# One step of a transformer layer on one NeuronCore: the light path's first product in sixteen short pieces, and the routing sums as separate items

## The chip, the cores and the metric

The kernel runs on one core of a Trainium2 chip. Its time is device time in microseconds, from the start of the program to its end. The hardware profiler gives, for one execution, when each instruction ran on each engine: TensorE (PE, with its weight loads as PEld), VectorE (DVE), ScalarE (ACT), GpSimd (POOL) and SyncE (SP), whose work here is to start DMA transfers. A lower time is better, and the result must agree with the reference.

## The reference

For 4 sequences of 1024 tokens with 256 features, the layer computes

```
xn = layernorm(x)
out = x + attention(xn) + ffn(xn)
attention: qkv = xn @ W_qkv + b_qkv, 16 heads; softmax(q k^T * scale + causal mask) @ v; @ W_out + b_out
ffn:       light = gelu(rms_norm(xn, g_l) @ w1_l + b1_l) @ w2_l + b2_l          # all tokens, hidden width 128
           s = xn . routing_token
           50 times: a = c - eps * logsumexp((s + b) / eps);  b = -relu(s + a)
           scores = exp((s + a + b) / eps); the 256 best tokens of each sequence are chosen
           heavy = gelu(rms_norm(xn_chosen, g_h) @ w1_h + b1_h) @ w2_h + b2_h   # hidden width 1024
           light + heavy at the chosen rows
```

The change touches `rms_norm(xn) @ w1_l` (the light path's first product, 256 features to 128 hidden units for 4096 tokens) and the sums over partitions in the 50 iterations and in the search for the 256th best score.

## The kernel before

There are three stages. The **front** (to about 145 us in the profile) normalises the tokens, multiplies by W_qkv, and begins attention. The **middle** is attention in 16 steps, each step 4 heads' worth of 1024 x 1024 causal scores. The **end** (from about 597 us) multiplies by W_out, adds the light path's second product, and runs the heavy path for the chosen tokens.

A step f of the middle has these kinds of work, which appear as items:

- `TP`, `P1`, `SPLIT`, `LQK`, `STORE`, `LOAD`: preparation. q and k are fetched (LQK), turned on DVE (TP, line 1253), cut into three bfloat16 pieces (P1 on ACT, SPLIT on POOL), stored, and loaded again as matmul operands.
- `C`: scores for the row maxima. TensorE computes them in bfloat16 (line 1034) into two PSUM areas `psM`, used in turn, and DVE takes the maximum of each row (line 1268, one custom instruction and a read of its accumulator for each block of up to 1024 columns). There are 24 such items in a step. They run one step ahead of the exponentials.
- `MXT`, `MAX`, `MW`, `LM`: the maxima are turned (DVE line 1281), cut in three, stored to DRAM (SP line 708) and loaded back as three more rows of the operand (SP line 715). The first scores of a step for the exponential wait for that.
- `E`: the scores again, now with the maximum subtracted within the product (TensorE line 1076), into a ring of three PSUM banks `psE`, and the exponential on ACT (line 904). 38 items in a step.
- `CAUSAL`: POOL sets the part above the diagonal to zero (line 1747). `PV`: probabilities times v in float32 (TensorE line 1094), 12 items in a step; the result is turned and divided on DVE (`OT` line 1291, `OREC` line 1296) and scaled on POOL (`SA`), and SP stores it (line 742).
- `R` and `S`: one of 50 routing iterations, one of 17 search rounds. Each has a short chain over ACT, DVE and POOL. On DVE a routing iteration is a transpose (line 1301) and a sum (line 1303) that waits for it; a search round is a sum, a transpose and a sum (lines 1308, 1310, 1312), each waiting for the one before.
- `L`: the light path's first product, 8 items of 512 tokens (TensorE line 1041, 4 float32 passes each), in the PSUM areas of `C`; DVE copies each result over its own input `xrT` (line 1356). ACT applies the gelu at the beginning of the end stage (line 933).
- `KEY`, `TIES`, `SLOTS`, `HOT`, `N`, `G`: when the 50 iterations and the search are done and the last C item is through, DVE and TensorE number the chosen tokens, and POOL gathers their rows. `XC` and `CX` load and prepare the first inputs of the end stage.

**What sets the order.** The function `schedule()` writes one list of items for each engine before the kernel is built. It holds estimates of how long each item takes (the tables `TENSOR`, `VECTOR`, ...), keeps a clock for each engine, and places, again and again, the ready item with the earliest due time. The due times are multiples of `STEP`, for example

```
        if kind == "C":
            return STEP * (x[1] - 1.61 + (NU * x[2] + x[3]) / (4 * NU))
        if kind == "E":
            return STEP * (x[1] + x[2] / NE)
```

On the chip each engine then runs its list strictly in order, and semaphores make it wait for what it needs. So a change to the tables or chains moves items everywhere, also kinds that the change does not name.

## Time and profile before

| | |
|---|---|
| three timed runs | 704.91, 706.35, 706.52 us; median 706.35 |
| profiled execution, first to last instruction | 705.6 us |
| PE busy / DVE busy / ACT busy / POOL busy | 660.3 / 563.1 / 392.4 / 380.6 us |
| middle stage until the last C item is through (147 to 554.2 us) | DVE busy 390.19 of 407.20 us |
| from there to the first product of the end stage (554.2 to 597.3 us) | 43.1 us |
| end stage (597.3 to 705.6 us) | 108.3 us |

The profiled execution's own time is known only as its span, 705.6 us, which leaves 0.75 us to the median of the timed runs.

How to read it: a busy time is the sum of the records of an engine. For TensorE a record runs from a matmul's start to its modelled end and matmuls overlap, so the distance from one start to the next tells more than the length of a record. DVE instructions overlap a little too: the next may start some 0.07 to 0.09 us before the record of the one before ends. In a timeline, `x4` after a row means that four instructions are merged in it, and a bracket gives how long the engine stood idle before and what ended that.

### The profile page before, as it was taken

The numbers are of one execution on the slowest core, as the hardware profiler recorded it, in microseconds if no ns is written. First come the engines' busy times: TensorE is split into PE (matmuls) and PEld (weight loads), VectorE is DVE, ScalarE is ACT, GpSimd is POOL, SyncE is SP. The second block draws the span as 40 slices with busy tenths as digits, with TensorE's granted clock in tenths as the row PEclk, the third lists the DMA queues.
The fourth block names the chain that finished last, engine by engine and source line by source line (L and its number), as shares of the span: only waits on it lengthen the run. The fifth ranks groups of instructions, "written<-read, shape, count | busy, mean of one in ns | idle before, by whom it ended". The sixth has DMA issues, their size and how long they took to land. (4 is left out here: it accounts for less than half of the span.)

```text
span 705.6 us, 12334 instructions
## 1 busy us (share of the span) xinstructions
PE 660.3 (94%) x3923; PEld 291.7 (41%) x3923; DVE 563.1 (80%) x1587; ACT 392.4 (56%) x876; POOL 380.6 (54%) x774
## 2 busy tenths in 40 slices
PE   4995999899999999989999999999999999999995
PEld 2552555333333333323323333333333434678675
DVE  4853888899999999999999999999999595563211
ACT  2331322387877777728858868777776565230210
POOL 4663550358858657657886755554543274431603
PEclk9997999899999999979999999999999999999999
DMA  8675999769786676795999648458484261956512
GB/s 274 195 183 159 230 237 235 173 134 153 136 140 138 90 139 103 97 145 94 164 152 150 122 87 120 74 54 118 79 159 35 42 123 34 207 107 163 106 60 30
DMA packets 259776, 92.48 MB, mean 131 GB/s; under 512 B 229808, under 2 KB 245328, under 8 KB 256592
## 3 DMA queue, kind: packets, MB, share of 16 engines
q1 hardware_dynamic: 258176, 89.60, 65.9%
q0 software_dynamic: 1536, 2.10, 1.7%
q8 instruction: 31, 0.51, 0.3%
q14 instruction: 33, 0.27, 0.2%
HBM read 56.65 MB, written 35.01 MB: 130 GB/s over the span
## 5 line engine op out<-in xcount | busy, mean ns | idle before, releaser
L1268 DVE CUSTOM_DVE_ANT_0 ps<-ps,maskrow 128x640 f32<-128x640 f32 (+7 forms) x512 | 375.3, 779 | 27.6 <-PE ps L1034 26.0
L904 ACT ACTIVATE strips<-ps 128x512 f32<-128x512 f32 (+1 forms) x608 | 313.0, 577 | 111.0 <-PE ps L1076 88.7
L1034 PE MATMUL ps<-QTk,QTq 96*128 96x512 bf16 (+3 forms) x768 | 190.5, 337 | 22.6 <-DVE mx L1268 15.4
L1076 PE MATMUL ps<-QTq,QTk 99*128 99x512 bf16 (+3 forms) x768 | 185.4, 331 | 1.5 <-DMA QTq<-m_d 0.6
L1094 PE MATMUL ps<-strips,vext 128*32 128x512 f32 (+3 forms) x1536 | 162.0, 497 | 0.9 <-DVE oT L1291 0.4
L1034 PEld LDWEIGHTS ps<-QTk,QTq 96*128 96x128 bf16 x768 | 53.7, 98 | 170.9 <-DVE mx L1268 137.2
L1076 PEld LDWEIGHTS ps<-QTq,QTk 99*128 99x128 bf16 x768 | 68.4, 98 | 88.3 <-ACT strips L904 40.2
L1747 POOL TENSOR_SCALAR_AFFINE_SELECT strips<-strips 128x512 f32<-128x512 f32 x128 | 79.4, 636 | 41.6 <-ACT strips L904 41.2
L994 PE MATMUL ps<-shared,xrT 128*128 128x384 f32 (+1 forms) x256 | 94.9, 503 | 0.1
L1268 DVE DVE_READ_ACCUMULATOR2_ANT mx<- 128x1 f32 x512 | 72.3, 141 | 0.0
L1640 POOL TENSOR_TENSOR r<-qkT,pieces 128x1024 f32<-128x1024 f32 x16 | 34.1, 2132 | 50.2 <-ACT pieces L883 41.9
L994 PEld LDWEIGHTS ps<-shared,xrT 128*128 128x128 f32 x256 | 47.3, 196 | 26.6 <-issue 2.7
L1094 PEld LDWEIGHTS ps<-strips,vext 128*32 128x32 f32 x1536 | 31.3, 108 | 63.7 <-issue 50.2
L875 ACT ACTIVATE xrT<-ps 128x256 f32<-128x256 f32 x32 | 12.2, 380 | 60.2 <-PE ps L979 60.2
L1487 DVE TENSOR_TENSOR QTk<-ps,QTq 128x256 f32<-128x256 f32 x32 | 13.2, 422 | 34.1 <-PE ps L1141 34.1
L1665 POOL TENSOR_TENSOR pmo<-oT,rden 128x256 f32<-128x256 f32 x32 | 19.9, 621 | 38.0 <-DVE rden L1296 37.9
L1762 POOL TENSOR_TENSOR QTq<-QTq,shared 128x1024 f32<-128x1024 f32 x8 | 18.8, 2356 | 36.5 <-DMA QTq<-in_L_attn_inputs 36.3
L1644 POOL TENSOR_TENSOR pieces<-r,pieces 128x1024 bf16<-128x1024 f32 x16 | 34.1, 2130 | 1.3
L1730 POOL TENSOR_SCALAR route<-lns,rm 128x1 f32<-128x1 f32 x50 | 13.1, 261 | 37.4 <-ACT lns L913 31.2
L883 ACT ACTIVATE pieces<-qkT 128x1024 bf16<-128x1024 f32 x16 | 17.0, 1064 | 22.3 <-DVE qkT L1253 22.3
L1169 PE MATMUL ps<-QTk,w1h 128*128 128x512 f32 x64 | 28.3, 595 | 0.9 <-ACT QTk L939 0.9
L1809 POOL DMA_INDIRECT out<-vext,idx x8 | 12.6, 1573 | 29.1 <-DVE vext L1535 28.0
(154 smaller groups left out, 668.3 us busy)
## 6 DMA issues: line engine op xcount, KB each, us to landing
pieces_d<-pieces SPq DMA_DIRECT2D x64, 192.0 KB, 3.5
qk<-qkv_d SPq DMA_DIRECT2D x64, 128.0 KB, 3.9
qkv_d<-shared SPq DMA_DIRECT2D x16, 384.0 KB, 4.0
QTq<-pieces_d SPq DMA_DIRECT2D x16, 384.0 KB, 5.1
QTk<-pieces_d SPq DMA_DIRECT2D x16, 384.0 KB, 7.6
QTq<-pieces_d SPq DMA_DIRECT2D x16, 256.0 KB, 5.7
QTk<-pieces_d SPq DMA_DIRECT2D x16, 256.0 KB, 8.3
vext<-qkv_d SPq DMA_DIRECT2D x16, 256.0 KB, 5.8
```

Source lines behind the costliest of these rows:

```text
L904: nc.scalar.activation(dst, src, ACT.Exp, scale=SCALE).then_inc(exp_done, 1)
L994: mm = pe.matmul(psA[u][:, h, 0:n], transposed(t)[:, k, :], w_qkv[:, k, HW * h:HW * h + n], start=(k == 0), stop=(k == KE - 1))
L1034: mm = pe.matmul(psM[:, s, at:at + n], QTq[0:W, f % 3, c * 1024 + qb * P:c * 1024 + (qb + 1) * P], QTk[0:W, f % 3, c * 1024 + k0:c * 1024 ...
L1076: mm = pe.matmul(psE[:, (NE * q + j) % ES, k * n:(k + 1) * n], QTk[0:W + 3, q % 3, c * 1024 + kb * P:c * 1024 + (kb + 1) * P], QTq[0:W + 3 ...
L1094: mm = pe.matmul(psO[32 * c:32 * c + 32, 512 - n:512], vext[:, u, 8 * c + kb, :], strip_at[h, kb][:, c, :], start=(kb == 0), stop=(kb == 4 ...
L1169: mm = pe.matmul(psG[:, m % 2, :], w1h[:, k, c * P:(c + 1) * P], xgT[:, k, h * 512:(h + 1) * 512], start=(k == 0), stop=(k == KE - 1))
L1268: ins = nc.vector.tensor_tensor_reduce(scores, scores, maskrow[:, 1024 - n:1024], 1.0, MASKED, ALU.add, ALU.max, mx[:, f % 2, 8 * c + qb:8 ...
L1640: pool.tensor_tensor(r1[:, :], qkT[:, :], pieces[:, f % 2, 0, :], ALU.subtract).then_inc(piece_done, 1)
L1644: pool.tensor_tensor(pieces[:, f % 2, 2, :], r1[:, :], pieces[:, f % 2, 1, :], ALU.subtract).then_inc(piece_done, 1)
L1665: pool.tensor_tensor(pmo[:, q % 2, 16 * h:16 * h + 16, :], oT[:, h, :, 0:D], rden[:, h, :].unsqueeze(2).to_broadcast([P, 16, D]), ALU.mult ...
L1747: pool.affine_select(out=diag, in_=diag, pattern=[[0, 4], [1, P]], compare_op=ALU.is_ge, fill=0.0, base=0, channel_multiplier=-1).then_inc ...
L1762: pool.tensor_tensor(x_in2[:, u], x_in2[:, u], bias_o[:, 0:1, :].to_broadcast([P, 4, E]), ALU.add).then_inc(c_x, 1)
```

## The change

The light product is cut into 16 items of 256 tokens (`NL = STEPS`). They leave the chains of their own and the two PSUM areas of C, and join the ring of three banks of the exponentials: after the E item number 20 of each step, the ring has one L item. ACT, not DVE, copies the result to `xrT`. `exp_done` and `qk_ps` count the items of the ring, so every wait on them is numbered by the place in the ring. The routing iteration's DVE work becomes two items `R` and `RS`, the search round's three items `S`, `ST1`, `ST2`. The tables get new estimates for all of these.

```
-NL = 8
+NL = STEPS
+LIGHT_AT = 20
+
+def exps_ring():
+    ring = []
+    for q in range(STEPS):
+        for j in range(NE):
+            ring.append(("E", q, j))
+            if j == LIGHT_AT:
+                ring.append(("L", q))
+    return ring
+
+RING = exps_ring()
+RING_AT = {x: n for n, x in enumerate(RING)}
...
-TENSOR = {"ST": 0.25, "L": 1.75, "TIES": 2.5, "SLOTS": 2.1, "N": 0.5}
-VECTOR = {... "R": 0.36, "S": 0.8, "ST": 0.2, "SMAX": 1.2, "L": 0.67, ...}
-SCALAR = {"P1": 1.1, "RX": 0.5, "R": 0.25}
+TENSOR = {"ST": 0.25, "L": 0.88, "TIES": 2.5, "SLOTS": 2.1, "N": 0.5}
+VECTOR = {... "R": 0.13, "RS": 0.11, "S": 0.19, "ST1": 0.2, "ST2": 0.2, "ST": 0.2, "SMAX": 1.2, ...}
+SCALAR = {"P1": 1.1, "L": 0.33, "RX": 0.5, "R": 0.25}
...
-        ("Tensor", "E"): [("E", q, j) for q in range(STEPS) for j in range(NE)],
+        ("Tensor", "E"): list(RING),
-        ("Tensor", "L"): [("L", n) for n in range(NL)],
-        ("Vector", "L"): [("L", n) for n in range(NL)],
-        ("Scalar", "E"): [("E", q, j) for q in range(STEPS) for j in range(NE)],
+        ("Scalar", "E"): list(RING),
-        ("Vector", "R"): [("R", r) for r in range(N_ITERS)],
-        ("Vector", "S"): [("S", r) for r in range(ROUNDS)],
+        ("Vector", "R"): [x for r in range(N_ITERS) for x in (("R", r), ("RS", r))],
+        ("Vector", "S"): [x for r in range(ROUNDS) for x in (("S", r), ("ST1", r), ("ST2", r))],
...
         if kind == "L":
-            return STEP * (STEPS - 0.8 + 0.1 * x[1])
+            before = RING[RING_AT[x] - 1]
+            return STEP * (before[1] + before[2] / NE)
...
+            def light_rows(n):                       # ScalarE
+                at = RING_AT["L", n]
+                act.wait_ge(qk_ps, at + 1)
+                nc.scalar.activation(xrT[:, 0, LW * n:LW * n + LW], psE[:, at % ES, 0:LW], ACT.Copy).then_inc(exp_done, 1)
...
+            def light_products(n):                   # TensorE
+                at = RING_AT["L", n]
+                pe.wait_ge(exp_done, at + 1 - ES)
+                pe.wait_ge(fold_done, N_FOLD - 1)
+                for k in range(KE):
+                    mm = pe.matmul(psE[:, at % ES, 0:LW], w1l[:, k, :], xrT[:, k, LW * n:LW * n + LW],
+                                   start=(k == 0), stop=(k == KE - 1))
+                mm.then_inc(qk_ps, 1)
...
             def hidden(i, u):
-                s, at = place["L", 2 * i + u]
-                act.wait_ge(free[s], at + 1)
+                act.wait_ge(exp_done, RING_AT["L", NL - 1] + 1)
...
             def route_sum(r):
                 dve.wait_ge(re_done, r + 1)
                 nc.vector.transpose(rT[:, :], rsum[:, :].to_broadcast([P, 32])).then_inc(rt_done, 1)
+
+            def route_total(r):
+
                 dve.wait_ge(rt_done, r + 1)
                 nc.vector.tensor_reduce(zsum[:, :], rT[:, :], AX.X, ALU.add).then_inc(zsum_done, 1)
...
-            def light_rows(n):                       # VectorE
-                s, at = place["L", n]
-                dve.wait_ge(full[s], at + 1)
-                nc.vector.tensor_copy(xrT[:, 0, 512 * n:512 * n + 512], psM[:, s, 0:512]).then_inc(free[s], 1)
```

What moves, in three places. `order` rows are instructions in program order; `x4` means four in a row.

TensorE before, in the last step, behind the last C item: `L1076` is E, `L1094` is PV, `L1041` is a light product of 512 tokens, `L1057` is N (the numbers of the chosen tokens).

```order
L1076 MATMUL ps<-QTq,QTk 128x256 x4
L1041 MATMUL ps<-xrT,w1l 128x512 x2
L1057 MATMUL ps<-tokid,qk 128x2 x16
L1076 MATMUL ps<-QTq,QTk 128x128 x4
L1076 MATMUL ps<-QTq,QTk 128x512 x2
L1094 MATMUL ps<-strips,vext 32x512 x4
L1076 MATMUL ps<-QTq,QTk 128x512 x3
L1041 MATMUL ps<-xrT,w1l 128x512 x2
```

TensorE now, at the one light product left in the last step: `L1109` is E, `L1127` is PV, `L1094` is now the light product, `L1079` is N.

```order
L1109 MATMUL ps<-QTq,QTk 128x512 x2
L1127 MATMUL ps<-strips,vext 32x256 x4
L1109 MATMUL ps<-QTq,QTk 128x512
L1094 MATMUL ps<-xrT,w1l 128x256 x2
L1079 MATMUL ps<-tokid,qk 128x2 x16
L1109 MATMUL ps<-QTq,QTk 128x512 x3
L1127 MATMUL ps<-strips,vext 32x128 x4
```

Before, 7 of the 8 long products stand behind the last C item; now 14 of the 16 short ones stand ahead of it, one in each step. Behind the last C item there stood 48 E and 18 PV items before, and there stand 61 and 24 now: E and PV run a quarter of a step later against C. The first E of a step stood behind the C item (c 1, u 2) of the step ahead (one exception: c 2, u 5), and now stands behind (c 2, u 0 to 3).

VectorE before, late in the middle: `L1301` and `L1303` are the transpose and the sum of a routing iteration, `L1268` are row maxima, `L1291` and `L1296` belong to the outputs.

```order
L1268 ISA ps,mx<-ps,maskrow 128x768
L1268 ISA mx 128x1
L1301 STREAM_TRANSPOSE rT<-rsum 128x32
L1303 TENSOR_REDUCE zsum<-rT 128x1
L1268 ISA ps,mx<-ps,maskrow 128x896
L1268 ISA mx 128x1
```

VectorE now, at such a place: `L1336` and `L1341` are the same two, `L1303` are now the row maxima, `L1326` and `L1331` the outputs.

```order
L1303 ISA ps,mx<-ps,maskrow 128x896
L1303 ISA mx 128x1
L1336 STREAM_TRANSPOSE rT<-rsum 128x32
L1303 ISA ps,mx<-ps,maskrow 128x1024
L1303 ISA mx 128x1
L1326 STREAM_TRANSPOSE oT<-ps 128x512
L1341 TENSOR_REDUCE zsum<-rT 128x1
```

Something else now stands between the two in 44 of the 50 iterations; of the 34 pairs in the search rounds, 32 are parted.

SyncE before, towards the end of the middle: `L742` stores an attention output, `L708` and `L715` store and load the row maxima, `L781` loads the result of the routing.

```order
L776 DMA na_d<-route 128x2
L742 DMA sa_d<-pmo 32x32x16 x4
L781 DMA na_all<-na_d 128x4x2
L708 DMA m_d<-mP 32x3x32 x4
L715 DMA QTq<-m_d 3x4096
```

SyncE now: `L762` is the store of the output, `L728` and `L735` those of the maxima.

```order
L796 DMA na_d<-route 128x2
L801 DMA na_all<-na_d 128x4x2
L698 DMA vext<-qkv_d 128x32x16
L762 DMA sa_d<-pmo 32x32x16 x4
L728 DMA m_d<-mP 32x3x32 x4
L735 DMA QTq<-m_d 3x4096
```

The order of the two stores is the same, but the output that this store waits for is now turned on DVE two C items before the end of C, where it was turned 14 items before it. One thing more moved: the preparation of the steps runs ahead. The last `TP` (step 15) stood on DVE in step 10 of the C items and stands now in step 7; in steps 3 to 7 of C there were six preparations and are now nine.

## Rows read from the trace of the kernel before

**Rows 1.** Windows: busy us of each engine in two stretches, count of instructions, clock.

```profile
core 0: us, PE busy (x) PEld busy (x) DVE busy (x) ACT busy (x) POOL busy (x), PEclk, DMA share, GB/s
147.00:554.20 407.20, 394.87 (x2741) 132.40 (x2739) 390.19 (x1135) 301.55 (x705) 258.61 (x568) 0.99 0.71 113
554.20:597.30 43.10, 41.19 (x327) 18.00 (x323) 26.89 (x70) 25.64 (x49) 23.37 (x29) 1.00 0.39 81
```

**Rows 2.** Groups, 147 to 554.2 us: line, operation, count | busy us, mean ns | idle before.

```profile
L1268 DVE CUSTOM_DVE_ANT_0 ps<-ps,maskrow 128x512 f32<-128x512 f32 x449 | 328.4, 780 | 13.3 <-PE ps L1034 11.7
...
L1034 PE MATMUL ps<-QTk,QTq 96*128 96x512 bf16 (+3 forms) x670 | 163.8, 334 | 10.4 <-DVE mx L1268 9.1
...
L1291 DVE STREAM_TRANSPOSE oT<-ps 128x512 f32<-128x512 f32 x29 | 20.6, 711 | 0.7 <-PE ps L1094 0.4
...
L1301 DVE STREAM_TRANSPOSE rT<-rsum 128x32 f32<-128x32 f32 x50 | 10.0, 199 | 0.0
...
L1308 DVE TENSOR_REDUCE counted<-reach 128x3 f32<-128x96 f32 x17 | 4.0, 234 | 0.0
```

**Rows 3.** Timeline of VectorE, two stretches: start us, us, what.

```profile
316.18 0.25 DVE L1308 TENSOR_REDUCE counted<-reach 128x3 f32<-128x96 f32 x1
316.46 0.28 DVE L1310 STREAM_TRANSPOSE countT<-counted 128x96 f32<-128x96 f32 x1
316.78 0.25 DVE L1312 TENSOR_REDUCE count<-countT 128x3 f32<-128x96 f32 x1
316.94 0.96 DVE L1268 CUSTOM_DVE_ANT_0 ps<-ps,maskrow 128x768 f32<-128x768 f32 x1
...
323.10 0.21 DVE L1301 STREAM_TRANSPOSE rT<-rsum 128x32 f32<-128x32 f32 x1
323.34 0.19 DVE L1303 TENSOR_REDUCE zsum<-rT 128x1 f32<-128x32 f32 x1
323.45 0.21 DVE L1281 STREAM_TRANSPOSE mxT<-mx 128x32 f32<-128x32 f32 x1
323.59 0.83 DVE L1268 CUSTOM_DVE_ANT_0 ps<-ps,maskrow 128x640 f32<-128x640 f32 x1
```

**Rows 4.** Timeline of VectorE, the copy of the early light product.

```profile
353.32 0.69 DVE L1356 COPY xrT<-ps 128x512 f32<-128x512 f32 x1
```

**Rows 5.** Timeline of TensorE around the early light product.

```profile
351.40 1.88 PE L1041 MATMUL ps<-xrT,w1l 128*128 128x512 f32 x4
353.12 0.60 PE L1076 MATMUL ps<-QTq,QTk 99*128 99x512 bf16 x2
```

**Rows 6.** The chain that ended last: start us, us, what.

```profile
590.29 0.43 PE ps L1076 x2
590.72 1.72 PE ps L1041 x4
...
592.88 1.00 PE ps L1094 x8
...
597.98 0.86 PE ps L1141 x4
```

**Rows 7.** Timeline of TensorE behind the last C item, its three idle spells.

```profile
562.11 0.38 PE L1076 MATMUL ps<-QTq,QTk 99*128 99x512 bf16 x1 [0.37 <-DMA QTq<-m_d]
...
573.37 1.98 PE L1041 MATMUL ps<-xrT,w1l 128*128 128x512 f32 x4 [0.86 <-DVE xrT L1356]
...
581.36 0.56 PE L1057 MATMUL ps<-tokid,qk 128*128 128x2 bf16 x16 [0.68 <-DVE qk L1417]
```

**Rows 8.** Groups of the whole span: a ScalarE copy of 256 columns; the turned q and k.

```profile
L875 ACT ACTIVATE xrT<-ps 128x256 f32<-128x256 f32 x32 | 12.2, 380 | 60.2 <-PE ps L979 60.2
...
L1253 DVE STREAM_TRANSPOSE qkT<-qk 128x1024 f32<-128x1024 f32 x16 | 19.8, 1240 | 2.9 <-DMA qk<-qkv_d 2.9
```

**Rows 9.** Timeline of SyncE's DMA issues around the end of C.

```profile
539.79 3.17 SPq L742 DMA_DIRECT2D sa_d<-pmo  x4
...
555.56 1.72 SPq L708 DMA_DIRECT2D m_d<-mP  x4
```

68 lines of the change are left out of this document (40 added, 28 removed).

## The prediction

> **What bounds the kernel now.** I read first the windows of busy time, cut where the last C item is through and where the end stage starts. From 147 to 554.2 us DVE is busy 390.19 of 407.20 us, and ACT only 301.55 [rows 1]. TensorE shows 394.87 us there, more than DVE, so the second view must tell which of the two is the limit: the groups of this stretch with their idle times. DVE's C items waited 11.7 us for TensorE in all, TensorE's matmuls for DVE 9.1 us [rows 2]. The records of TensorE overlap, so I price its work by distances between starts. Two E products of 512 columns take 0.43 us, a PV product 1.00, a long light product 1.72 [rows 6], and a C item costs per column what E does. A step has 18,432 columns each of C and E (7.7 us each) and 4,608 columns in 12 PV products (some 9.2 to 9.4), together 25 us; a step lasts some 29 us (14 steps in 407). So DVE sets the pace of the middle, and TensorE has about 4 us free in each step.
>
> The Trainium skill says the same of the busy share ("Perfetto Trace Analysis", Identifying the Most-Contended Engine: for TensorE a high matmul busy share does not show that it is full). By the busy share the light pieces would find no room; that is the first rival below.
>
> Behind the last C item it is the other way round: of the 43.10 us up to the end stage DVE is busy 26.89, TensorE 41.19 [rows 1], and its only idle spells of weight are 0.37, 0.86 and 0.68 us [rows 7]. TensorE's own work sets this stretch, and 7 of the 8 light products stand in it. The end stage (108 us) gets the same instructions as before, so I leave it as it is.
>
> **Part one, DVE's work up to the last C item.** A route transpose starts 0.24 us before the sum that waits for it; a transpose of the same size (line 1281) with nothing waiting for it lets the next start after 0.14 [rows 3]. The split saves 0.10 where something stands between, 44 of 50 times: 4.4 us. In a search round the distances are 0.28 and 0.32 us, then 0.16 [rows 3]; parted, I take the records less the overlap, 0.25 - 0.09 and 0.28 - 0.07, so 0.12 and 0.11 are saved, 17 rounds less two adjacent pairs: 3.7 us. Together 8.1 us, from 50 and 17 instances [rows 2]. The price is latency: the sum now stands behind a C item of up to 1.2 us. The 50 iterations keep their places among the C items, so it costs nothing unless the routing result is late at the end of C.
>
> The Trainium skill speaks against this saving ("VectorE: DVE Perf Modes", The DRAIN you can't avoid: the next operation starts only when the pipeline is empty, and a semaphore between two costs nothing extra). The trace disagrees, 0.14 us against 0.24 for the same size. By that rule the 8.1 us are zero; that is a rival too.
>
> DVE also loses the early light copy, 0.69 us record, 0.6 net [rows 4], and one output transpose that now comes after the end of C, 0.7 [rows 2]. Sum: 8.1 + 0.6 + 0.7 = 9.4 us less work ahead of the end of C, where DVE is the limit.
>
> **Part two, TensorE up to there.** It gains 14 short products. A short product is four passes of 256 columns with as many weight loads as a long one. The trace has this shape in the end stage: four 256-column float32 passes take 0.86 us [rows 6], half of 1.72, so the additional loads are hidden. 14 x 0.86 = 12.1 us more, less the early long one (1.72): +10.4. But 13 E items (0.215 each, 2.8 us) and 6 PV products (4.5 times 512 columns, 4.5 us) now come after the end of C: -7.3. Net +3.1 us into room that was some 50 us over these steps. Can a light piece starve DVE for a moment? The early long one is the best witness: 1.72 us on TensorE [rows 5], and DVE went on without a wait from its copy into the next items. The gaps between C items in TensorE's order are as long as before (at most 2.9 us of other work, both times). Bounds: at best the waits of 11.7 us shrink by 3 as E no longer leads C; at worst each of the 14 holds up a C item by its full 0.86, +12. Nearest to the witness, I take +1.5.
>
> ACT gets 16 copies of 256 columns at 0.38 us [rows 8], 0.4 us in a step in which it has over 7 us idle: nothing. The ring is one bank short for a moment once in a step; nothing either.
>
> The end of C comes 9.4 - 1.5 = 7.9 us earlier; bounds -12.4 and +2.6.
>
> **Part three, between the last C item and the end stage.** Of light products, 7 x 1.72 = 12.0 us go and 2 x 0.86 = 1.7 come: -10.3. The 13 E and 6 PV from part two arrive: +7.3. The three idle spells, 1.9 us, go: the m load (0.37) because more work stands ahead of step 15's first E, the others because DVE's copies no longer hold the PSUM areas. New waits: SyncE's store of an output (3.17 us of issue) now comes just before the store of the maxima (1.72) [rows 9], as its output is turned only two C items before the end. That delays the maxima's way by up to 3 us, but TensorE now has some 15 us of work before it needs them, against 11 before. The one-hot items on DVE and the gathers on POOL keep their length in a stretch that gets shorter, and may hold up N and the last masks. I take 0.7 for all of them (bounds 0 and 5, the latter a late chain of one-hots, N and gathers). Sum: -10.3 + 7.3 - 1.9 + 0.7 = -4.2; bounds -4.9 and +0.1.
>
> **Sum.** -7.9 - 4.2 = -12.1 against the profiled 705.6 us gives 693.5. The timed runs lie 0.75 us above the span (median 706.35), so 694.3. Since both savings rest on DVE being fed as before, I round to 695.
>
> **Rivals.**
> First, TensorE is as full as its busy share says. For it: 394.87 of 407.20. Against: the distances between starts. Then the net +3.1 us lengthens the middle, DVE's savings turn into waits, and only part three is gained: 706.35 + 3.1 - 4.2 = 705.3.
> Second, a semaphore between two DVE instructions costs nothing, the difference in rows 3 is something else. Then 12.1 - 8.1 = 4 us remain: 702.3.
> Third, slower: the preparation that runs ahead. In steps 3 to 7 nine preparations stand where there were six. DVE stops in front of a transpose until the q and k of that step have landed and POOL is through with the one before, and everything behind it on DVE stops too. Before, DVE waited for such a load once, 2.9 us [rows 8]. If six of the nine each wait 2.9 us, the middle gains 17.4, and the time is 694.3 + 17.4 = 711.7. It decides from 12 us of such waits, 1.3 for each. Against: SyncE and POOL have long idle spells in these steps, and two preparations in one step did no harm in the old order.
>
> **How the numbers follow.** Forecast 0.68; first rival 0.08, second 0.12, third 0.09; the remaining 0.03 I give to a change that does nothing measurable. About 0.3%, 2.1 us, is what a measurement of this kernel can tell from no change. Forecast and second rival are faster; the first lies at the border and is shared. Faster 0.84, same 0.07, slower 0.09. The range: the bounds of the parts give 689 on the good side, and on the other side 702.5 takes in the second rival and leaves out the first and the third. The likeliest case by itself spans 690 to 699.
>
> **What would show it.** In the profile after: the window up to the last C item ends near 546 us instead of 554.2, with DVE still busy about 96% of it; the distance between route transpose and next instruction is 0.14 us; C items' waits for TensorE are 11 to 15 us in all; the short light products take 0.86 us each; from the last C item to the end stage it is 38 to 40 us instead of 43.1, and the end stage is 108 us. The forecast is wrong if waits for line 1034's successor rise above 20 us (first rival), if the sums take as much of DVE as before (second), or if DVE shows idle time before the transposes of q and k (third).

## The result and the profile after

| kernel | median us (lowest to highest) | runs | ratio to before, 95% interval |
|---|---|---|---|
| before | 707.07 (704.91 to 709.77) | 20 | 1 |
| after | 705.17 (703.01 to 707.34) | 20 | 0.997 (0.9956 to 0.9984) |

The change makes the kernel 0.3% faster, about 2 us. I had predicted 695 with a range of 689 to 702.5, so the forecast was wrong: the time lies outside the range, on the side of the first rival (705.3). In the profiles the span went from 705.6 to 702.6 us. All comparisons are between executions in the faster of two states that the chip shows; the one profile taken in the slower state, that of light16 (710 us against a median of 701.5), gives no lengths of stages below.

The windows of busy time come first, cut at the same two events as in [rows 1] (busy us and count of each engine, TensorE's granted clock, DMA share, GB/s).

```profile
147.00:551.20 404.20, 392.39 (x2731) 139.45 (x2729) 380.08 (x1130) 299.95 (x705) 258.48 (x567) 1.00 0.68 114
551.20:594.30 43.10, 40.30 (x364) 16.20 (x363) 23.24 (x66) 32.45 (x65) 24.02 (x30) 0.96 0.46 89
594.30:702.60 108.30, 99.57 (x400) 74.51 (x400) 39.14 (x115) 20.74 (x34) 34.61 (x35) 0.98 0.51 109
```

The middle is 3.0 us shorter in these two profiles and not 7.9, and the section on the clock below shows that most of the 3.0 may be the clock's. The stretch from the last C item to the end stage is 43.1 us, as before, and not 38.9. The end stage is 108.3 us, as forecast. In the middle DVE's busy time fell from 390.2 to 380.1 us, 10 us, while the stretch gave only 3. DVE is now busy 94% of it and stands idle for 24 us instead of 17.

The groups of DVE in this stretch, which answer to [rows 2], say what the idle time waits for (busy us, mean ns | idle before, and what ended it):

```profile
L1303 DVE CUSTOM_DVE_ANT_0 ps<-ps,maskrow 128x640 f32<-128x640 f32 x448 | 328.1, 777 | 21.3 <-PE ps L1062 18.9
...
L1326 DVE STREAM_TRANSPOSE oT<-ps 128x512 f32<-128x512 f32 x28 | 19.9, 711 | 2.1 <-PE ps L1127 2.0
L1288 DVE STREAM_TRANSPOSE qkT<-qk 128x1024 f32<-128x1024 f32 x11 | 13.6, 1236 | 0.0
L1336 DVE STREAM_TRANSPOSE rT<-rsum 128x32 f32<-128x32 f32 x50 | 9.7, 194 | 0.1
L1341 DVE TENSOR_REDUCE zsum<-rT 128x1 f32<-128x32 f32 x50 | 8.4, 169 | 0.2
```

The row maxima (line 1303, line 1268 before) waited 18.9 us for TensorE instead of 11.7, and two output transposes waited 2.0 instead of 0.4. That is where most of DVE's saving went. The transposes of q and k (line 1288) waited for nothing, which speaks against the place that my third rival named.

The split itself looks as expected in the timeline of DVE, at a place like [rows 3]:

```profile
440.64 0.21 DVE L1316 STREAM_TRANSPOSE mxT<-mx 128x32 f32<-128x32 f32 x1
440.77 0.17 DVE L1336 STREAM_TRANSPOSE rT<-rsum 128x32 f32<-128x32 f32 x1
440.86 0.94 DVE L1303 CUSTOM_DVE_ANT_0 ps<-ps,maskrow 128x768 f32<-128x768 f32 x1
441.71 0.14 DVE L1303 DVE_READ_ACCUMULATOR2_ANT mx<- 128x1 f32 x1
441.71 0.18 DVE L1341 TENSOR_REDUCE zsum<-rT 128x1 f32<-128x32 f32 x1
442.13 1.10 DVE L1303 CUSTOM_DVE_ANT_0 ps<-ps,maskrow 128x896 f32<-128x896 f32 x1 [0.24 <-PE ps L1062]
```

The route transpose lets the next instruction start after 0.09 us, where the sum behind it had to wait 0.24 in [rows 3]. The last row already shows the other side: the next C item waits 0.24 us for TensorE.

In the stretch behind the last C item, TensorE's timeline (start, us, what, in brackets the idle time before) looks like this; [rows 7] showed three spells of 1.9 us in all:

```profile
577.28 1.03 PE L1094 MATMUL ps<-xrT,w1l 128*128 128x256 f32 x4
580.33 0.56 PE L1079 MATMUL ps<-tokid,qk 128*128 128x2 bf16 x16 [2.02 <-DVE qk L1455]
580.75 0.81 PE L1109 MATMUL ps<-QTq,QTk 99*128 99x512 bf16 x3
581.49 0.43 PE L1127 MATMUL ps<-strips,vext 128*32 128x128 f32 x8
581.85 1.55 PE L1109 MATMUL ps<-QTq,QTk 99*128 99x512 bf16 x3
583.33 1.94 PE L1127 MATMUL ps<-strips,vext 128*32 128x512 f32 x8
585.20 0.85 PE L1109 MATMUL ps<-QTq,QTk 99*128 99x512 bf16 x3
...
594.29 0.70 PE L1171 MATMUL ps<-shared,QTk 128*128 128x256 f32 x2 [0.69 <-ACT QTk L961]
```

TensorE waits 2.02 us for the one-hot items on DVE. After 1.5 us of work at the usual rate, three E products then take 1.48 us (581.85 to 583.33) where the three before them took 0.74, and eight PV passes take 1.87 where [rows 6] had 1.00: half the rate for 3.35 us, which costs 1.6 us. The granted clock of the window is 0.96. At the end another 0.69 us is a wait for the gelu on ACT. Together 2.0 + 1.6 + 0.7 = 4.3 us, where I had put 0.7. The gain of 4.2 us would have been there, and these 3.6 us took most of it away; 0.6 us of the stretch stays unexplained.

The timelines of DVE and of GpSimd show why the one-hots were late:

```profile
574.88 5.30 DVE L1455 TENSOR_SCALAR qk<-iota,slot 128x256 bf16<-128x256 f32 x6
580.10 0.60 DVE L1455 TENSOR_SCALAR qkT<-iota,slot 128x256 bf16<-128x256 f32 x2
```

```profile
575.80 0.64 POOL L1707 TENSOR_TENSOR pmo<-oT,rden 128x256 f32<-128x256 f32 x1
576.42 0.87 POOL L1801 TENSOR_TENSOR shared<-shared 128x256 f32<-128x256 f32 x1
577.37 2.34 POOL L1804 TENSOR_TENSOR QTq<-QTq,shared 128x1024 f32<-128x1024 f32 x1
```

Two one-hots take 0.60 us together, but six took 5.30 while GpSimd ran a mask, a product and two additions, the longest of them the bias addition at line 1804.

### The profile page after: what moved, and what is told of

Read it like the earlier page. It is cut to its first block, busy times and chain, and to the rows that moved or that the text cites. A ratio compares the mean times of both kernels' runs of the same rounds, so it can differ in the third digit from the quotient of the medians.

```text
span 702.6 us, 12414 instructions
## 1 busy us (share of the span) xinstructions
PE 657.8 (94%) x3955; PEld 298.1 (42%) x3955; DVE 549.0 (78%) x1579; ACT 398.7 (57%) x892; POOL 381.1 (54%) x774
## 4 chain that ended last, share of the span: by engine, by line
PE 50%; DVE 4%; DMA 1%; issue 1%; ACT 1%; SPq 0%; POOL 0%; POOLq 0%; ACTq 0%; DVEq 0%
PE ps L1127 13%; PE ps L1109 11%; PE ps L1062 10%; PE ps L1204 4%; PE ps L1216 4%; PE ps L1176 4%; PE ps L1171 2%; DVE ps L1303 2%; DMA QTk<-pieces_d 1%; PE ps L1094 1%; DVE qk L1455 1%; PE ps L1041 0%; SPq L721 0%; ACT strips L925 0%; ACT QTk L967 0%
## 5 line engine op out<-in xcount | busy, mean ns | idle before, releaser
L1303 DVE CUSTOM_DVE_ANT_0 ps<-ps,maskrow 128x640 f32<-128x640 f32 (+7 forms) x512 | 375.7, 776 | 34.6 <-PE ps L1062 32.0
L1062 PE MATMUL ps<-QTk,QTq 96*128 96x512 bf16 (+3 forms) x768 | 185.8, 332 | 20.7 <-DVE mx L1303 13.5
L1109 PE MATMUL ps<-QTq,QTk 99*128 99x512 bf16 (+3 forms) x768 | 185.1, 329 | 2.2 <-ACT strips L925 1.3
L1127 PE MATMUL ps<-strips,vext 128*32 128x512 f32 (+3 forms) x1536 | 164.0, 503 | 0.7 <-DVE oT L1326 0.5
L1062 PEld LDWEIGHTS ps<-QTk,QTq 96*128 96x128 bf16 x768 | 55.4, 98 | 159.3 <-DVE mx L1303 118.0
L1109 PEld LDWEIGHTS ps<-QTq,QTk 99*128 99x128 bf16 x768 | 66.7, 98 | 91.4 <-ACT strips L925 51.2
L1022 PE MATMUL ps<-shared,xrT 128*128 128x384 f32 (+1 forms) x256 | 97.0, 512 | 0.1
L1303 DVE DVE_READ_ACCUMULATOR2_ANT mx<- 128x1 f32 x512 | 72.1, 141 | 0.0
L1127 PEld LDWEIGHTS ps<-strips,vext 128*32 128x32 f32 x1536 | 31.5, 109 | 63.3 <-issue 50.3
L1707 POOL TENSOR_TENSOR pmo<-oT,rden 128x256 f32<-128x256 f32 x32 | 19.9, 621 | 43.3 <-DVE rden L1331 42.1
L1529 DVE TENSOR_TENSOR QTk<-ps,QTq 128x256 f32<-128x256 f32 x32 | 13.4, 423 | 36.7 <-PE ps L1176 35.8
L1804 POOL TENSOR_TENSOR QTq<-QTq,shared 128x1024 f32<-128x1024 f32 x8 | 18.8, 2354 | 37.2 <-DMA QTq<-in_L_attn_inputs 37.1
L1851 POOL DMA_INDIRECT out<-vext,idx x8 | 12.6, 1573 | 28.8 <-DVE vext L1577 27.7
L881 ACT ACTIVATE xr<-strips,xshift,xscale 128x256 f32<-128x256 f32 x32 | 18.8, 591 | 16.4 <-POOLq L1654 16.4
```

The lines of the kernel that those rows point to most:

```text
L1022: mm = pe.matmul(psA[u][:, h, 0:n], transposed(t)[:, k, :], w_qkv[:, k, HW * h:HW * h + n], start=(k == 0), stop=(k == KE - 1))
L1062: mm = pe.matmul(psM[:, s, at:at + n], QTq[0:W, f % 3, c * 1024 + qb * P:c * 1024 + (qb + 1) * P], QTk[0:W, f % 3, c * 1024 + k0:c * 1024 ...
L1109: mm = pe.matmul(psE[:, at % ES, k * n:(k + 1) * n], QTk[0:W + 3, q % 3, c * 1024 + kb * P:c * 1024 + (kb + 1) * P], QTq[0:W + 3, q % 3, q ...
L1127: mm = pe.matmul(psO[32 * c:32 * c + 32, 512 - n:512], vext[:, u, 8 * c + kb, :], strip_at[h, kb][:, c, :], start=(kb == 0), stop=(kb == 4 ...
L1303: ins = nc.vector.tensor_tensor_reduce(scores, scores, maskrow[:, 1024 - n:1024], 1.0, MASKED, ALU.add, ALU.max, mx[:, f % 2, 8 * c + qb:8 ...
```

## The experiments

Sixteen kernels ran. The stages are read from each kernel's profile: the middle from the turned maxima of step 2 (about 148 us) to those of step 16, the last, which close the last C item; then the stretch to the end stage. Steps are counted from 1 in this section. A length is that of one execution. "DVE idle" is the middle less DVE's busy time.

| kernel | middle | DVE busy | DVE idle | to end stage | ratio to before, 95% |
|---|---|---|---|---|---|
| before | 406.2 | 389.2 | 17.0 | 43.1 | 1 |
| after | 403.7 | 379.6 | 24.1 | 43.1 | 0.997 (0.9956 to 0.9984) |
| split_only | 402.9 | 381.8 | 21.1 | 44.3 | 1.0002 (0.9983 to 1.0021) |
| ring_only | 406.5 | 387.7 | 18.8 | 37.5 | 0.9918 (0.9891 to 0.9945) |
| joined | 410.1 | 388.4 | 21.7 | 43.3 | 1.0056 (1.0033 to 1.0078) |
| hold44 | 401.5 | 380.2 | 21.4 | 43.3 | 0.992 (0.9895 to 0.9946) |
| late_split | 414.6 | 380.2 | 34.4 | 37.5 | 1.0042 (1.0028 to 1.0056) |
| cx_small | 406.2 | 379.8 | 26.4 | 40.0 | 0.9921 (0.9896 to 0.9946) |
| light16 | - | - | - | - | 0.9916 (0.9888 to 0.9944) |
| lead | 423.0 | 383.1 | 39.9 | 39.2 | 1.0195 (1.017 to 1.0221) |
| light_twice | 416.0 | 379.9 | 36.1 | 44.2 | 1.0139 (1.0117 to 1.0161) |
| hold_joined | 409.4 | 389.3 | 20.1 | 41.9 | 1.0044 (1.003 to 1.0058) |
| hold_cx | 401.5 | 380.1 | 21.4 | 39.9 | 0.9889 (0.9871 to 0.9907) |
| ring_hold_cx | 408.1 | 388.1 | 20.0 | 38.5 | 0.996 (0.9946 to 0.9974) |
| ring_twice | 419.3 | 388.9 | 30.4 | 37.4 | 1.0092 (1.007 to 1.0113) |
| ring_cx | 406.5 | 387.7 | 18.8 | 36.2 | 0.9891 (0.9874 to 0.9908) |
| e_spread | 411.3 | 381.1 | 30.1 | 45.5 | 1.0079 (1.0051 to 1.0108) |
| e_block | 412.2 | 381.6 | 30.6 | 43.6 | 1.007 (1.0043 to 1.0096) |

**The clock in the middle.** The lengths in this table hide one thing that no term of my sum had: TensorE's granted clock fell to half for some us in the middle of some kernels, and not of others. The windows of before, after, cx_small and ring_hold_cx around such a fall (the last three columns are the granted clock, the DMA share and GB/s):

```profile
307.00:317.20 10.20, 8.50 (x23) 2.50 (x24) 9.23 (x30) 3.04 (x8) 4.02 (x11) 0.50 1.06 125
```

```profile
302.20:305.40 3.20, 3.20 (x26) 1.11 (x26) 1.74 (x4) 0.08 (x1) 3.13 (x4) 0.50 0.44 74
```

```profile
172.20:179.00 6.80, 6.80 (x29) 1.83 (x28) 4.30 (x14) 4.15 (x10) 6.17 (x10) 0.51 1.07 204
```

```profile
397.80:408.00 10.20, 8.12 (x25) 2.48 (x24) 8.52 (x28) 3.38 (x8) 3.96 (x13) 0.52 1.11 152
```

I call (1 - granted clock) x length, added up over short windows, the clock lost. In the middle it is 5.1 us before, 1.7 after, 5.1 in cx_small, 6.8 in split_only, 3.4 in joined and light_twice, 1.7 in e_spread and e_block, 5.1 in ring_hold_cx, 13.7 in lead, and 0 in ring_only, ring_cx, ring_twice, hold44, hold_joined, hold_cx and late_split. What it costs can be read from cx_small, whose instructions up to the last C item are those of after: it lost 3.4 us more there, its middle is 2.5 us longer, 406.2, and so as long as before at the same 5.1 us lost. At an equal clock these profiles show next to no gain in the middle; the timed 2 us say that there is a little. Over 133 executions of the seventeen kernels other than before, one kernel's executions differ by 0.57 us of span for each us of clock lost: an estimate of the price, and a correlation only, since the waits behind which the clock falls cost time as well. By their mean clocks the executions lose about 15 us before and after alike (0.979), so the timed 2 us are not the clock's. But those of ring_only lose 9.5 (0.986), of hold44 11.4, of late_split 11.2, of split_only 18.8 (0.973) and of ring_hold_cx 16.7 (0.976).

**The two parts by themselves.** split_only is the kernel before with the sums as items of their own:

```
+        ("Vector", "R"): [x for r in range(N_ITERS) for x in (("R", r), ("RS", r))],
+        ("Vector", "S"): [x for r in range(ROUNDS) for x in (("S", r), ("ST1", r), ("ST2", r))],
```

> The kernel before with the route and search sums as separate items, the light product left as it was (8 long pieces, PSUM areas of C); planned anew by the same schedule(). Theory A (DVE work saved ahead of the end of C no longer turns into time, because DVE then waits for TensorE more): DVE busy up to the last C item falls by about 8 us but the time only by 0 to 3 us, ratio 0.996 to 1.000. Theory B (the split pays in full, the light pieces eat it again): about -8 us, ratio 0.989.

ring_only is the kernel after with the sums as single items again, so that only the light product has moved:

```
-VECTOR = {... "R": 0.13, "RS": 0.11, "S": 0.19, "ST1": 0.2, "ST2": 0.2, ...}
+VECTOR = {... "R": 0.36, "S": 0.8, ...}
```

> The changed kernel with the sums joined again as items (cost table as before for them), so only the light product has moved; planned anew. Theory A: the end of C does not come earlier (DVE busy as before less 1.3 us, TensorE 3 us more), and the stretch behind it loses up to 4 us: ratio 0.994 to 1.000. Theory B: the light pieces in the middle cost more than they give behind it: slower than before, ratio 1.002 to 1.008.

The split alone took 7.4 us off DVE's work in the middle, 3.3 us off the middle, and nothing off the time: its profiled execution was 2.2 us shorter than its median, and its executions lost some 4 us more of the clock than those of before, about 2 us by the estimate above. The light pieces alone gained 0.8%, more than both together: the middle kept its length, with DVE's waits for TensorE at 14.5 us, and the stretch behind it lost 5.6 us. TensorE had 8 us more to do in that middle; it lost 5.1 us less of the clock there.

```profile
DVE ps L1303 <- PE ps L1062: 14.5, 40, 0.8
```

This is the line of ring_only's waits (engine, line, what it waited for: us in total, times, longest); before it was 11.7 and after it is 18.9. So in this order the short pieces could be added without a longer middle. Whether they would fit at an equal clock isn't shown; by the price above the middle would then have grown by some 3 us. Of the 3.5 us by which the executions of ring_only are shorter than those of after, some 3 are the clock's by the same estimate.

**The split on the same order.** joined is the kernel after with its lists as they are, except that each sum stands directly behind its transpose again:

```
+        if item[0] == "R":
+            joined.append(("RS", item[1]))
+        elif item[0] == "S":
+            joined += [("ST1", item[1]), ("ST2", item[1])]
```

> The changed kernel with every list of items as it is, except that on VectorE each sum stands directly behind the item it waits for again (44 route pairs and 32 search pairs closed up). Only the 8 us of DVE distance come back, no other item moves. If the split is worth its full 8 us in this order, the time is 8 us above the changed kernel (ratio to before 1.008). If DVE's savings turn into waits for TensorE, it is 0 to 3 us above it (ratio 0.997 to 1.001).

DVE's work rose by 8.8 us, for which I had written 8.1. The middle grew by 6.4 us and the time by 0.9%. In joined the distance between the two is back at 0.21 us (timeline of DVE):

```profile
446.03 0.17 DVE L1347 STREAM_TRANSPOSE rT<-rsum 128x32 f32<-128x32 f32 x1
446.24 0.19 DVE L1352 TENSOR_REDUCE zsum<-rT 128x1 f32<-128x32 f32 x1
446.34 0.96 DVE L1314 CUSTOM_DVE_ANT_0 ps<-ps,maskrow 128x768 f32<-128x768 f32 x1
```

That refutes the second rival: a wait on the instruction directly ahead costs DVE 0.1 us each time. By the Trainium skill's sentence ("VectorE: DVE Perf Modes", The DRAIN you can't avoid) that a semaphore costs nothing extra, taken as a rule, joined would have been level with after; the measurement decides against it for instructions as small as these. I had read the section too widely: it says this of chained tensor_copy, and also that a next operation which is not held starts earlier, with which the 0.09 us here agree.

joined says one thing more. It has the light pieces of ring_only, the sums adjacent as there, and the same work on DVE (388.4 and 387.7 us); only the lists differ, since those of after were planned for split sums. Yet its time is 711.4 us against 702.0, 9.4 us more, 3.6 of them in the middle and 5.8 in the stretch behind it, where 11 matmuls of E, 3 PV products and one light piece more stand. So on its own order the split is worth 0.9%, and the lists that the planner wrote for it lose more than that. The run-ahead, the clock and the meeting on GpSimd below are parts of this; it was not taken apart further.

late_split tests the price that I had put at nothing, latency. It has ring_only's lists, and only the sums stand one item later on DVE:

```
+        if item[0] == "R":
+            waiting.append(("RS", item[1]))
+        elif item[0] == "S":
+            waiting.append(("ST1", item[1]))
```

> All lists of items as the kernel with the light product moved and the sums joined (ring_only) has them; only on VectorE the sum of a route or search pair stands one item later than the item it waits for. No replanning. If the split pays where nothing else moves (as joined against the changed kernel says, 6 us), the middle from the maxima of step 2 to those of step 16 takes 400 to 402 us instead of 406.5, the stretch behind it stays at 37.5, and the time is 5 to 6 us below ring_only: ratio to before 0.983 to 0.986. If savings on DVE always turn into waits for TensorE, it is that of ring_only, 0.990 to 0.993.

DVE's work fell by 7.5 us against ring_only and the middle grew by 8. The waits of late_split, first ACT's, then DVE's:

```profile
ACT strips L941 <- PE ps L1125: 45.1, 70, 3.2
ACT lns L956 <- DVE zsum L1357: 45.1, 45, 3.1
```

```profile
DVE ps L1319 <- PE ps L1078: 29.7, 64, 1.0
```

ACT's logarithm waited 45.1 us for the sum, at 45 of the 50 iterations, where it had waited 11.6 in ring_only. ACT works its list in order, so the exponentials behind it come later too, and I read the rest from that: the ring is full, TensorE waits, and DVE waits for TensorE 29.7 us instead of 14.5. The clock has no part in it, as it stayed at 1.00 in this middle. The later sum costs more than the split saves, unless the list of ACT is written for it. In the kernel after it is: there this wait is 8.4 us, and before it was 11.0.

**How full TensorE is.** light_twice computes each of the short pieces twice, in the order of the kernel after:

```
-                for k in range(KE):
+                for k in (0, 1, 0, 1):
```

> The changed kernel with each light piece computed twice on TensorE (8 passes of 256 columns instead of 4, the second overwrites the first); lists of items, waits and all other instructions as in the changed kernel. TensorE has 0.86 us more work in each of the 16 steps, 14 of them ahead of the end of C. If TensorE has room in the middle, as I assumed (rival one wrong), the middle stays within 3 us of 403.7 and the two pieces behind the last C item add 1.7 us: ratio to before 0.999 to 1.004. If TensorE's load on the light pieces comes out of DVE's pace there, the middle gets up to 12 us longer: ratio 1.010 to 1.016.

light16 goes the other way:

```
-                    mm = pe.matmul(psE[:, at % ES, 0:LW], w1l[:, k, :], xrT[:, k, LW * n:LW * n + LW],
+                    mm = pe.matmul(psE[:, at % ES, 0:16], w1l[:, k, :], xrT[:, k, LW * n:LW * n + 16],
```

> The changed kernel with 16 instead of 256 columns in each light piece (the rest of the light product is left out); order, waits and number of instructions as in the changed kernel. TensorE has 0.8 us less work in each step. If TensorE's work on the light pieces holds DVE up in the middle (DVE idle 24.1 us, 7.1 more than before), the middle falls from 403.7 to about 397 us and the whole by 8 us, ratio 0.986. If the pieces are hidden there and the idle time comes from the order of the items, the middle stays at 402 to 404 and only the two pieces behind the last C item are seen, 1.6 us: ratio 0.994 to 0.995.

The doubled pieces are 14 x 0.86 = 12.0 us more work in the middle, and the middle grew by 12.3 us with DVE's work unchanged; the time grew by 1.7%, 12 us, for 13.8 us in all 16 pieces. A shortened piece still takes 0.39 us from its start to the next product's where the full one takes 0.86, so light16 leaves out 7.5 us in all and not the 13 that I expected. It gained 0.5% (0.9916 against 0.997), some 4 us. So more TensorE work costs nearly its full price, and less of it gives a part.

ring_twice has the same doubling in the order of ring_only, where DVE has 8 us more to do:

> ring_only (pieces in the ring, sums as single items) with each light piece computed twice: 14 x 0.86 = 12.0 us more TensorE work in the middle, 1.7 us behind the last C item. If TensorE has room only where VectorE's work is long (its room shrinks by what the split saves), VectorE's 8 us more of busy time here leave that much room, and the middle grows by some 4 to 6 us only: time 0.8 to 1.1% over ring_only, 707.5 to 710 us. If TensorE is as full in this order as in the changed kernel, the middle grows by 12 to 13 us as it did there, and the time is 1.9 to 2.2% over ring_only, 715 to 718 us. If TensorE has the room that my prediction gave it, only the 1.7 us in the tail show: 704 us.

The middle grew by 12.8 us, the time by 1.7% against ring_only. DVE's work does not hide it there either:

```profile
147.00:567.80 420.80, 411.85 (x2837) 153.91 (x2833) 390.40 (x1134) 306.82 (x718) 259.77 (x567) 1.00 0.68 110
```

Is it the length of the block, 1.72 us in one piece? e_spread and e_block add the same 0.86 us per step in products for the exponentials, e_spread in four places, e_block in one:

```
+SPREAD = (2, 12, 17, 27)
+                    for _ in range(2 if j in SPREAD else 1):
```

```
+BLOCK = 12
+                    for _ in range(5 if j == BLOCK else 1):
```

> The changed kernel, in which four of the 38 exponential score products of a step are computed twice (each 0.215 us more, the four some 10 items apart): 0.86 us more TensorE work per step, 12 to 13 us in the middle, in small parts. If what costs is the block of 1.7 us in one piece (light_twice), small parts go beside VectorE's C items and the middle grows by 2 to 4 us: time +0.3 to 0.6% over the changed kernel, 707 to 709 us. If TensorE's work as such sets the pace together with VectorE, the middle grows by 10 to 13 us as with light_twice: +1.5 to 1.9%, 716 to 718 us.

> The changed kernel, in which one of the 38 exponential score products of a step is computed five times (0.86 us more in one block, 8 items ahead of the light piece): the same work as e_spread in one place. If the length of the block decides, this costs clearly more than e_spread, 8 to 12 us against 2 to 4; if the total decides, both cost the same 10 to 13 us, 716 to 718 us.

The middle grew by 7.6 us with the four small parts and by 8.5 with the block, the time by 1.1% and 1.0% against after. Whether the added work stands in one piece or in four makes no difference that these runs can tell. Both cost less than light_twice (0.6 to 0.7 us for each us added), and why the light pieces are dearer than the E products stays open.

With this I can correct my own account of TensorE. I had left out what it costs to go from E to PV. The timeline of TensorE before shows it:

```profile
440.59 0.38 PE L1076 MATMUL ps<-QTq,QTk 99*128 99x512 bf16 x1
440.90 0.43 PE L1094 MATMUL ps<-strips,vext 128*32 128x128 f32 x8
...
443.62 0.38 PE L1076 MATMUL ps<-QTq,QTk 99*128 99x512 bf16 x1
443.93 1.07 PE L1094 MATMUL ps<-strips,vext 128*32 128x512 f32 x8
```

An E product of 512 columns takes 0.215 us, but PV starts 0.31 us behind its start: 0.1 us in front of a PV product. That is the middle value of 39 such places before; a light piece, float32 too, starts 0.22 us behind such an E. Taken 12 times a step it is 1.2 us.

An estimate of TensorE's work in the middle follows: C and E at 7.7 us for the 48 products of a step, PV at 9.3 + 1.2, light pieces at 0.86, each times the count in the window. It gives 369.5 us before, of 406.2, which leaves 36.7 us free, not 50. After it is 372.5 of 403.7, 31.2 free; light_twice 384.5 of 416.0, 31.5 free; ring_only 377.6 of 406.5, 28.9 free; ring_twice 390.5 of 419.3, 28.8 free; e_spread 384.7 of 411.3, 26.5 free. Doubling the pieces leaves the free time where it was. In no kernel did it fall below 26; hold44 has 27.8, and joined, late_split and lead have more than before, 37.6, 37.0 and 46.1. The half-rate stretches are part of it: without the clock lost, 31.6 us are free before and 29.5 after. My forecast, 3.1 us more work in 7.9 us less time, asked for 36.7 - 11.0 = 25.7 us, less than any kernel has. So of the 50 us of room about 13 did not exist and some 26 to 30 were not used by any order here, with two PSUM areas between TensorE and DVE and three banks between TensorE and ACT. What was left for a shorter middle was some 10 us, of which the pieces took 3.

**Preparation that runs ahead.** The first steps were slower after: from the turned maxima of step 2 to those of step 8, 179.97 us instead of 175.54. hold44 keeps the fetch of q and k of a step from standing earlier than 4.4 steps ahead:

```
-                return latest(done.get(("landed", ("LQK", x[1]))), ...
+                return latest(STEP * (x[1] - 4.4), done.get(("landed", ("LQK", x[1]))), ...
```

> The changed kernel, where schedule() may not place the turning of q and k (TP) of step f before 4.4 steps ahead of f, the lead that it had in the first steps of the old order. The preparation is then spread over the middle, one in a step. If the run-ahead of the preparation is what cost the gain (steps 3 to 8 of the maxima took 180.0 us against 175.5 before), these steps take 176 or less, and the time falls by about 4 us below the changed kernel, ratio to before 0.991. If it isn't, the time is that of the changed kernel within 1 us, since the same preparation then weighs on later steps.

The windows of steps 3 to 8, before, after and in hold44:

```profile
147.91:323.45 175.54, 166.71 (x1141) 55.77 (x1144) 169.34 (x493) 125.92 (x298) 123.77 (x262) 0.97 0.77 126
```

```profile
147.45:327.42 179.97, 170.56 (x1171) 59.09 (x1170) 169.57 (x496) 134.80 (x314) 149.05 (x275) 0.99 0.89 152
```

```profile
148.88:323.03 174.15, 168.62 (x1165) 59.30 (x1164) 164.87 (x490) 128.99 (x307) 122.87 (x260) 1.00 0.73 125
```

In the kernel after GpSimd has 25 us more to do in these steps and the DMA engines are busy 89% of them. hold44 takes both back; these steps take 174.2 us between the same two events, and the time is 0.5% lower (0.992 against 0.997). The later steps then take 227.4 us instead of 223.7, since they get the preparation back, so the middle as a whole gains 2.2 us. The clock has a share: hold44 lost none in these steps, after 1.7 us and before 5.1, so that before's 175.54 is long for its work. Of the 3.1 us between the mean spans of after and hold44, some 2 are the clock's by the estimate above. Whether the crowd also makes the clock fall isn't shown. hold_joined is hold44 with joined's edit:

> The kernel with the preparation held back (hold44), and on VectorE each sum again directly behind the item it waits for, no other item moved. Tells what the split is worth when the preparation does not run ahead: if its 8 to 9 us of DVE time come back in full, the ratio to before is 1.003 to 1.005 (0.992 for hold44); if half of it is lost to waits either way, 0.997 to 0.999.

DVE's work rose by 9.2 us, the middle by 7.9, the time by 1.2%. The split is worth at least as much once the preparation is spread; the intervals of the ratios don't tell 1.2% from joined's 0.9.

**E against C.** A quarter of a step was all that E fell behind C, and lead takes it back with 0.3 STEP in the due times:

```
-            return STEP * (x[1] + x[2] / NE)
+            return STEP * (x[1] - 0.3 + x[2] / NE)
```

> The changed kernel with the due times of E and of the light pieces 0.3 of a step earlier, so that E keeps closer to C (50 E and 20 PV items behind the last C item instead of 61 and 24). TensorE's work behind the last C item is then 5.4 us less (11 E at 0.215, 4 PV) and about as much more ahead of it. If the middle has room on TensorE, the middle stays near 404 and the time falls by 4 to 5 us, ratio 0.990. If the middle has none, it gets longer by as much and the time is that of the changed kernel, 0.997.

It lost 2.3% against after. ACT's logarithm waits 26.7 us for the sum and DVE 35.8 us for TensorE, at a granted clock of 0.97 in the middle. It moved too much at once, so it says only that a closer lead is no way to give DVE its C items.

**The stretch behind the last C item.** cx_small shortens the bias addition on GpSimd:

```
-                pool.tensor_tensor(x_in2[:, u], x_in2[:, u], bias_o[:, 0:1, :].to_broadcast([P, 4, E]), ALU.add).then_inc(c_x, 1)
+                w = 1 if i == 0 else E
+                pool.tensor_tensor(x_in2[:, u, :, 0:w], x_in2[:, u, :, 0:w], bias_o[:, 0:1, 0:w].to_broadcast([P, 4, w]), ALU.add).then_inc(c_x, 1)
```

> The changed kernel, but GpSimd adds the output bias to the first two input blocks of the end stage in one column of 256 only (2 instructions of 2.37 us become short; the bias of those blocks is left out otherwise). If the one-hot items of DVE are slow because they run beside these additions (5.30 us for six of them from 574.88 us), TensorE's 2.02 us of idle time at 578 us and the slow matmuls that follow (581.9 to 585.2 at half the clock) go, and the stretch from the last maxima to the end stage falls from 43.1 to 39 to 40 us: ratio to before 0.991 to 0.993. If TensorE's own work sets this stretch, it stays at 43, ratio 0.997.

DVE's one-hots and GpSimd's addition at the same place, timelines of cx_small:

```profile
578.17 3.27 DVE L1455 TENSOR_SCALAR qk<-iota,slot 128x256 bf16<-128x256 f32 x6
```

```profile
580.52 0.21 POOL L1805 TENSOR_TENSOR QTq<-QTq,shared 128x4 f32<-128x4 f32 x1
```

and the window of the stretch:

```profile
554.40:594.40 40.00, 39.08 (x363) 16.09 (x362) 21.35 (x66) 32.51 (x65) 19.61 (x30) 1.00 0.50 96
```

The six one-hots take 3.27 us instead of 5.30. TensorE's wait of 2.02 us is gone, the clock is 1.00 throughout, and the stretch is 40.0 us, with the wait for the gelu as the only one left. The prediction of 38.9 for it was nearly right without the collision, and the time is 0.5% lower than after. The Trainium skill has the mechanism ("SBUF — State Buffer", SBUF: two separate sides): VectorE in some modes and GpSimd share a pair of ports which one instruction holds to its end. The traces agree in direction, 5.30 against 3.27 us for the same six instructions, but don't show which port is held.

hold_cx moves the two additions in GpSimd's list instead, and has hold44's edit; ring_hold_cx does the same to ring_only, and ring_cx moves the additions alone in ring_only:

```
+    pool_items = [x for x in order["Pool"] if x[0] != "CX"]
+    pool_items.insert(pool_items.index(("SA", STEPS - 1, 0)) + 1, ("CX", 0))
+    pool_items.insert(pool_items.index(("CAUSAL", STEPS - 1, 1, 7)) + 1, ("CX", 1))
+    order["Pool"] = pool_items
```

> The kernel with the preparation held back (hold44), and GpSimd's two bias additions (2.37 us each) moved behind the one-hot items: the first behind the output of half 0 of the last step, the second behind the last mask. If the slow one-hots beside these additions hold up the stretch behind the last C item (as the 3.2 us of the kernel with the short additions say), it falls from 43.3 to 39.5 to 40.5 us and the ratio from 0.992 to 0.987 or 0.988. If the additions are late for the end stage there, that stage grows from 108.2 us by up to 3 and nothing is gained.

> The kernel with the light product moved and the sums joined (ring_only), with the preparation held back and GpSimd's two additions moved as in hold_cx. Its preparation ran ahead little before, so holding it should change the middle by no more than 2 us (406.5 in ring_only); behind the last C item the gain from the moved additions is at most the 1 us that TensorE still waited for one-hots. Ratio 0.989 to 0.992, that is about ring_only's 0.9918. If it is far better, the run-ahead costs also where DVE has its full work.

> ring_only with the two bias additions on GpSimd moved ahead, away from VectorE's one-hot items. In ring_only the stretch from the last C item to the end stage is 37.5 us, 5.6 shorter than in the changed kernel. If ring_only has the same meeting of one-hots and bias addition, this brings it to some 34 to 36 us and the time to 0.3 to 0.5% under ring_only (699 to 700 us). If ring_only's tail is short because the two don't meet there, nothing is left to gain: within 0.2% of ring_only, 702 us.

hold_cx gains 3.5 us in the stretch against hold44 and is 1.1% faster than before. ring_cx is as fast (0.9891) by another way: its middle is 5 us longer, its stretch 3.7 shorter. Against ring_only its stretch is 1.3 us shorter (36.2 against 37.5), less than expected, and the two ratios overlap. Both beat before and after. The additions still meet one-hots in hold_cx (timeline of DVE):

```profile
576.25 4.66 DVE L1460 TENSOR_SCALAR qkT<-iota,slot 128x256 bf16<-128x256 f32 x6
```

but TensorE's longest wait there is 1.16 us and its clock stays at 1.00 in the stretch, where hold44 had two waits of 1.40 and 1.46 us and then products at half the rate. ring_hold_cx is slower than ring_only by 0.4%, which I had not expected. Its middle is 1.5 us longer and holds the 10.2 us at half rate that the clock's windows show, where ring_only has none; its executions lose 7.2 us more of the clock, some 4 us by the estimate, and are 3.2 us longer. So the clock is enough to account for the loss. What made it fall at that place in this order is open.

## Why the prediction was wrong

*DVE's work, part one: right.* Forecast 9.4 us less ahead of the end of C, measured 9.6. The distance between dependent instructions is real (joined, hold_joined), and on a fixed order 0.7 of it turned into a shorter middle.

*"TensorE has about 4 us free in each step", "room that was some 50 us", new waits +1.5: the step that failed.* The new waits were 7.1 us (DVE idle 17.0 to 24.1), and 9.4 in cx_small, which has after's middle at before's loss of clock. Two errors lie in it. I left out 1.2 us a step for going from E to PV, so the room was 37 us. And I took the rest as usable. It is not: work added to TensorE lengthened the middle by its full price in the profiles (light_twice, ring_twice) or two thirds of it (e_spread, e_block), with DVE's work untouched. DVE's work counts as well, 0.7 of each us (joined). Two engines at 94% and 92% of a stretch, coupled through two areas, set the pace together, and a saving on one of them is handed over as waiting. My first rival, whose busy share of 394.87 us I had argued away with the Trainium skill's "Perfetto Trace Analysis" (Identifying the Most-Contended Engine: busy matmuls don't show a full engine), got nearly the right time, 705.3, and that was luck: it put +3.1 us on the middle and -4.2 on the stretch behind it, and they came out at -2.5 and 0.0. Its reason is only half shown, since ring_only took the light pieces without a longer middle, though at a better clock.

*"Both savings rest on DVE being fed as before": not priced.* The sum took the savings from the old lists and the same feeding in the new ones. joined and ring_only, alike but for their lists, are 9.4 us apart, about as much as my whole sum missed. Which items in the lists do it is open beyond what is told above.

*"The price is latency ... it costs nothing": holds in this order, wrong as a rule.* late_split made it 8 us of the middle.

*Preparation that runs ahead: the mechanism real, its place and size wrong.* I looked for it in front of the transposes of q and k, where it was 0.0. Steps 3 to 8, where GpSimd and the DMA engines were crowded, took 4.4 us more than before and 5.8 more than in hold44; 3.6 of the 5.8 come back in the later steps. hold44 as a whole gained 0.5% of the time, part of it by the clock. What in the crowd holds DVE up wasn't taken apart.

*Part three, -4.2: the sum of work right, "0.7 for all of them" wrong.* The light products left and E and PV arrived as counted. But the one-hots, which I let "keep their length", met a bias addition on GpSimd: 2.0 us of waiting, 1.6 us at half rate behind it and 0.7 us for the gelu. I had named a late chain of one-hots as the bound of this term, at 5 us, and it came out at 4.3. With the addition shortened, 3.1 us came back.

*What the clock did.* I left the clock as it was. On average that holds, 0.979 both times, but two single profiles can't carry a difference of 3 us: after's middle lost 1.7 us of the clock and before's 5.1.

*The account.* Predicted -12.1. The middle lost 5.4 of it (7.9 against 2.5), the stretch behind it 4.2; the timed difference of some 2 us is smaller still than the spans' 3.0, and the interval (1.1 to 3.1 us) holds both. The 0.75 us that I added from span to time came from the median of three runs; in every run behind it the time lies 1.7 to 2.1 us above its own span, and 20 runs of before have a median of 707.07.

*The range.* Its upper end left out the first rival, at a chance of 8%. Its only evidence against was a sum of my own of TensorE's work that had never been tried against a row, and it had the row of the busy time for it.

## What to carry to other kernels

When two engines are both above 90% in a stretch and hand each other work through one or two buffers, price a saving on one at a part of its size, and test the room on the other by adding work to it, not by summing durations. Splitting an instruction from the one that waits for it saves 0.1 us a time on VectorE, but only if the consumer's engine has its list rewritten for the later result. After a planner has moved items, look also at what now runs side by side on engines that no term of the sum mentions: here a GpSimd addition beside VectorE's one-hots took back most of a term. Price the new lists as a change of their own, with a kernel that has them and not the saving. And before the lengths of a stretch are compared between two profiles, compare TensorE's granted clock in it.
